# A decoder layer: layer-norm work moved between VectorE and ScalarE, and path exit codes made on TensorE

## The edit

The first norm's statistics are taken one turn earlier (VectorE, GpSimd), and ScalarE applies it at the start of a turn as scale and bias. VectorE's additions of the attention output alternate with the statistics of the second norm; its last four V evacuations alternate with the normalisation. The reduction of squares moves ahead of the additions. The squared norm of a normalised row is made from variance and deviation (a scaled identity times a constant, one matmul) and no longer by squaring the transposed rows and two matmuls. In the path phase the exit code of a pair is the sum of two bf16 matmuls in PSUM; VectorE's `exits` is gone, and the order of its steps changes.

```diff
# GpSimd, attention
-                        inverse_deviation(pool, n, moments_a, eps_a, rstd_a, norm_next)
+                        first_shift(n)
...
                         inverse_deviation(pool, k, moments_b, eps_b, rstd_b)
+                        pool.wait_ge(rstd_b, k + 1)
+                        pool.tensor_tensor(spread_y, moments[:, :, 1], rstd[:, :], ALU.mult).then_inc(spread_y_done, 1)
+                        pool.wait_ge(spread_y_done, k + 1)
+                        pool.tensor_tensor(square_y, spread_y, rstd[:, :], ALU.mult).then_inc(square_y_done, 1)
...
+                def first_shift(n):
+                    inverse_deviation(pool, n, moments_a, eps_a, rstd_a, norm_next)
+                    pool.wait_ge(rstd_a, n + 1)
+                    pool.tensor_tensor(product_a, norm_next[1][:, :, 0], norm_next[2], ALU.mult)\
+                        .then_inc(product_a_done, 1)
+                    pool.wait_ge(product_a_done, n + 1)
+                    apart(pool)
+                    pool.tensor_scalar(shift_a, product_a, -1.0, None, ALU.mult).then_inc(shift_a_done, 1)
# GpSimd and VectorE, the order of turns (n one ahead)
-                turn(None, None, 0)
-                turn(0, None, 1)
-                with pool.Fori(0, NG - 2) as g:
-                    turn(g + 1, g, g + 2)
+                first_shift(0)
+                turn(None, None, 1)
+                turn(0, None, 2)
+                with pool.Fori(0, NG - 3) as g:
+                    turn(g + 1, g, g + 3)
+                turn(NG - 2, NG - 3, None)
# TensorE, distances
-                        for c in range(KC):
-                            ins = pe.matmul(bank(1, b)[:, 0:P], neg_half[:, :], e_buf[:, b, c, :],
-                                            start=False, stop=(c == KC - 1))
-                        ins.then_inc(dist_psum, 1)
+                        pe.matmul(bank(1, b)[:, 0:P], neg_half_d[:, :], e_buf[:, b, 0, :],
+                                  start=False, stop=True).then_inc(dist_psum, 1)
# ScalarE, attention
+                    if n is not None:
+                        act.wait_ge(shift_a_done, n + 1)
+                        if not isinstance(n, int) or n > 0:
+                            act.wait_ge(xnt_psum, n * G)
+                        for b in range(G):
+                            act.activation(xn[:, b, :], x_in[:, b, :], ACT.Identity, bias=shift_a[:, b:b + 1],
+                                           scale=norm_next[2][:, b:b + 1]).then_inc(xn_ready, 1)
...
+                        act.wait_ge(square_y_done, k + 1)
+                        for b in range(G):
+                            act.activation(e_buf[:, b, 0, :], ident[:, :], ACT.Copy, scale=square_y[:, b:b + 1])
                         for b in range(G):
                             act.wait_ge(ynt_psum, k * G + (b + 1))
-                            act.activation(xn_t[:, b, :, :].rearrange("p c n -> p (c n)"), bank(1, b), ACT.Copy)
-                            act.activation(e_buf[:, b, :, :].rearrange("p c n -> p (c n)"), bank(1, b),
-                                           ACT.Square).then_inc(ynt_ready, 1)
+                            act.activation(xn_t[:, b, :, :].rearrange("p c n -> p (c n)"), bank(1, b), ACT.Copy)\
+                               .then_inc(ynt_ready, 1)
# VectorE, attention
-                        dve.wait_ge(x_loaded, n * 32 + 32)
-                        moments_of(dve, n, lambda b: x_in[:, b, :], stats_a, moments_a, norm=norm_next)
+                        first_moments(n)
...
+                        dve.wait_ge(squared, f + 1)
+                        dve.tensor_reduce(head_grid(sum_sq), heads(c1), AX.X, ALU.add).then_inc(sum_sq_done, 1)
                     if k is not None:
                         dve.wait_ge(x_res_ready, k + 1)
-                        for b in range(G):
+                        def add_attention(b):
                             dve.wait_ge(attn_psum, k * G + (b + 1))
                             dve.tensor_tensor(x_res[:, b, :], x_res[:, b, :], bank(1, b), ALU.add)\
                                .then_inc(x1_ready, 1)
-                        moments_of(dve, k, lambda b: x_res[:, b, :], stats_b, moments_b,
-                                   before_tile=lambda b: dve.wait_ge(x1_ready, k * G + (b + 1)))
-                    if f is not None:
-                        evacuate(dve, f, v_buf, b_qv_sb[:, D:2 * D], v_psum, v_ready, range(G))
-                    if k is not None:
-                        normalise(dve, k, lambda b: x_res[:, b, :], lambda b: yn[:, b, :], rstd_b, yn_ready)
-                    if f is not None:
-                        dve.wait_ge(squared, f + 1)
-                        dve.tensor_reduce(head_grid(sum_sq), heads(c1), AX.X, ALU.add).then_inc(sum_sq_done, 1)
+                        def next_attention(b):
+                            if b + 1 < G:
+                                add_attention(b + 1)
+                            dve.wait_ge(x1_ready, k * G + (b + 1))
+                        add_attention(0)
+                        moments_of(dve, k, lambda b: x_res[:, b, :], stats_b, moments_b, before_tile=next_attention)
+                    if f is not None:
+                        evacuate(dve, f, v_buf, b_qv_sb[:, D:2 * D], v_psum, v_ready, range(BANKS))
+                    if k is not None:
+                        dve.wait_ge(rstd_b, k + 1)
+                    for b in range(G):
+                        if k is not None:
+                            dve.tensor_scalar(yn[:, b, :], x_res[:, b, :], moments[:, b, 0:1], rstd[:, b:b + 1],
+                                              ALU.subtract, ALU.mult).then_inc(yn_ready, 1)
+                        if f is not None and b < G - BANKS:
+                            evacuate(dve, f, v_buf, b_qv_sb[:, D:2 * D], v_psum, v_ready, [BANKS + b])
...
                         top_queries(f)
-                    if n is not None:
-                        normalise(dve, n, lambda b: x_in[:, b, :], lambda b: xn[:, b, :], rstd_a, xn_ready,
-                                  norm_next)
+                def first_moments(n):
+                    dve.wait_ge(x_loaded, n * 32 + 32)
+                    moments_of(dve, n, lambda b: x_in[:, b, :], stats_a, moments_a, norm=norm_next)
# path phase, TensorE
+                for m in range(PAIRS):
+                    exits = ps[4 + m % 2][:, 0:2 * P]
+                    pe.wait_ge(up_done, m + 1)
+                    if m > 1:
+                        pe.wait_ge(scan_done, m - 1)
+                    pe.matmul(exits, step_ident, code[:, m % 2, :], start=True, stop=False)
+                    pe.matmul(exits, ones_bf[:, :], steps_2j.rearrange("p i j -> p (i j)"), start=False, stop=True)\
+                      .then_inc(code_psum, 1)
# path phase, VectorE
-                def exits(m):
-                    own = code[:, m % 2, :].rearrange("p (i j) -> p i j", i=2)
-                    dve.wait_ge(up_done, m + 1)
-                    dve.scalar_tensor_tensor(own, own, STEP, steps_2j.unsqueeze(1).to_broadcast([P, 2, P]),
-                                             ALU.mult, ALU.add).then_inc(code_done, 1)
...
-                    dve.tensor_tensor_scan(upper_flat[:, at], upper_flat[:, at], code[:, m % 2, :],
+                    dve.tensor_tensor_scan(upper_flat[:, at], upper_flat[:, at], ps[4 + m % 2][:, 0:2 * P],
                                            0.0, ALU.add, ALU.min).then_inc(scan_done, 1)
...
                     above(2 * m)
                     if m:
-                        stops(m - 1)
+                        ups(m - 1)
                     along(2 * m)
                     if m:
-                        ups(m - 1)
+                        stops(m - 1)
                     above(2 * m + 1)
                     if m:
-                        exits(m - 1)
+                        spread(m - 1)
                     along(2 * m + 1)
-                    if m:
-                        spread(m - 1)
```

More of the change, by code:

```diff
@@ L95, in decoder_layer @@
         head_of_row = sb("head_of_row", [P, HEADS])
-        neg_half = sb("neg_half", [P, P])
+        neg_half_d = sb("neg_half_d", [P, P])
         before = sb("before", [P, P], BF16)
@@ L171, in decoder_layer @@
         ctx_norm = carve(G)
+        product_a, shift_a = carve(G), carve(G)
+        spread_y, square_y = carve(G), carve(G)
         sum_pl = carve(P)
@@ L274, in _ @@
                 step(pool.memset(ones_bf[:, :], 1.0))
-                step(pool.memset(neg_half[:, :], -0.5))
+                step(pool.memset(neg_half_d[:, :], -0.5 * D))
                 step(pool.memset(tiny[:, :], 1e-9))
@@ L314, in decoder_layer @@
         x_res_ready = sem("x_res_ready")
+        product_a_done, shift_a_done = sem("product_a_done"), sem("shift_a_done")
         xnt_psum, xnt_ready = sem("xnt_psum"), sem("xnt_ready")
@@ L344, in decoder_layer @@
         ynt_psum, ynt_ready = sem("ynt_psum"), sem("ynt_ready")
```

(51 more changed lines are left out.)

## The program it belongs to

```python
# x, ctx: 64 sequences x 128 rows x 256
x = x + attention(layernorm(x), wq, bq, wk, bk, wv, bv, wo, bo)
    # 16 heads; a score of each query (norm, entropy, variance) keeps the top 3 to 10 per head
x = x + align(ctx, layernorm(x))
    # per sequence: 128 x 128 Euclidean distances, dynamic time warping cost,
    # backtracked path, rows of ctx added along the path
x = x + moe(layernorm(x), ...)
    # 8 experts, top 2, hidden 512, layer norm and gelu inside, final layer norm
```

## Baseline

| what | value |
|---|---|
| median time of three runs | 1670.76 us (1670.68 to 1673.7) |
| profiled execution, its own time | 1673.24 us |
| its span | 1671.4 us |
| TensorE matmul busy | 1183.0 us, 71% |
| VectorE busy | 1241.0 us, 74% |
| ScalarE busy | 689.7 us, 41% |
| GpSimd busy | 635.5 us, 38% |

### Its profile

One profiled execution on the slowest core, in us unless ns is written; L12 is line 12 of the kernel. 1 busy time (PEld: TensorE's weight loads), 2 busy tenths in 40 slices (PEclk: granted clock), 3 DMA queues, 4 the chain that ended last, 5 costly groups with the idle time before them and its releaser, 6 DMA issues. The chain is left out here.

```text
span 1671.4 us, 26229 instructions
## 1 busy us (share of the span) xinstructions
PE 1183.0 (71%) x6392; PEld 933.7 (56%) x6393; DVE 1241.0 (74%) x3225; ACT 689.7 (41%) x1768; POOL 635.5 (38%) x578
## 2 busy tenths in 40 slices
PE   5589898898998710025664399999999999999000
PEld 4578787787787610024554166667666676666000
DVE  4788878888877549976785377778777787776486
ACT  2266555664665410014443044444444444444132
POOL 4252341531523100003777333333433334334596
PEclk9799999999999765556665699999999999999555
DMA  2304034042141226526763312111121111210595
GB/s 86 101 1 139 30 108 138 0 138 86 52 138 58 82 72 244 173 96 236 253 230 115 99 50 65 52 62 60 60 66 53 61 60 58 66 49 34 206 350 204
DMA packets 130368, 176.78 MB, mean 106 GB/s; under 512 B 11660, under 2 KB 109712, under 8 KB 128016
## 3 DMA queue, kind: packets, MB, share of 16 engines
q1 hardware_dynamic: 117648, 142.53, 26.7%
q0 software_dynamic: 12672, 33.71, 5.4%
HBM read 114.05 MB, written 63.19 MB: 106 GB/s over the span
## 5 line engine op out<-in xcount | busy, mean ns | idle before, releaser
L1550 PE MATMUL bank<-arena 128*128 x1088 | 241.1, 380 | 0.5 <-ACT arena L1578 0.5
L1531 PE MATMUL bank<-arena 128*128 x544 | 240.2, 594 | 0.1
L1550 PEld LDWEIGHTS bank<-arena 128*128 128x128 f32 x1088 | 204.6, 191 | 27.2 <-issue 0.7
L1486 POOL DMA_INDIRECT pair_out_scratch<-arena x136 | 138.0, 1015 | 198.5 <-ACT arena L1585 164.7
L1622 DVE TENSOR_TENSOR arena<-bank,arena 128x512 f32<-128x512 f32 x136 | 94.0, 691 | 142.8 <-PE bank L1531 142.8
L1531 PEld LDWEIGHTS bank<-arena 128*128 128x128 f32 x544 | 103.6, 191 | 116.8 <-issue 115.1
L1184 POOL DMA_INDIRECT slots_scratch<-arena x128 | 123.8, 967 | 78.8 <-issue 72.5
L1572 ACT ACTIVATE arena<-bank 128x256 f32<-128x256 f32 x136 | 45.3, 384 | 244.1 <-PE bank L1521 244.1
L1595 ACT ACTIVATE arena<-arena 128x512 f32<-128x512 f32 x136 | 85.7, 630 | 103.2 <-DVE arena L1643 100.0
L491 PE MATMUL bank<-arena 128*128 128x256 f32 x512 | 118.1, 387 | 9.9 <-DVE arena L390 9.9
L491 PEld LDWEIGHTS bank<-arena 128*128 128x128 f32 x512 | 98.1, 194 | 26.0 <-issue 12.9
(11 more groups left out here) (258 smaller groups left out, 2791.0 us busy)
## 6 DMA issues: line engine op xcount, KB each, us to landing
arena<-slots_scratch SPq DMA_DIRECT2D x136, 129.0 KB, 2.2
arena<-x_dram SPq DMA_DIRECT2D x34, 512.0 KB, 4.4
arena<-ctx_rows_dram SPq DMA_DIRECT2D x32, 512.0 KB, 6.9
arena<-pair_out_scratch SPq DMA_DIRECT2D x32, 512.0 KB, 7.8
x_scratch<-arena SPq DMA_DIRECT2D x14, 1024.0 KB, 7.1
arena<-x_scratch SPq DMA_DIRECT2D x28, 512.0 KB, 8.0
arena<-ctx_cols_dram SPq DMA_DIRECT2D x16, 512.0 KB, 9.4
arena<-w_dram SPq DMA_DIRECT2D x16, 512.0 KB, 10.5
```

The lines of the kernel that those rows point to most:

```text
L1486: pool.indirect_dma_start(out=pair_out[:, :], out_offset=bass.IndirectOffsetOnAxis(ap=dest_now[j][:, u:u + 1], axis=0), in_=y[j][:, u, :], ...
L1531: ins = pe.matmul(ps[u][:, :], xs_t[:, u, c, :], pick(w1_sb, e[u])[:, :, c, :].rearrange("p e n -> p (e n)"), start=(c == 0), stop=(c == K ...
L1550: ins = pe.matmul(ps[4 + u][:, 0:D], h_t[:, u, c, :], pick(w2_sb, e[u])[:, :, c, :].rearrange("p e n -> p (e n)"), start=(c == 0), stop=(c ...
```

## Expected

The prediction took the serial VectorE chain at each attention turn's end to bound the turn. Seven middle turns 38, last turn +4, first -4, path +4 sum to 42 us saved: 1629 us, 1606 to 1650 eight times in ten.

## Measured

The edit saved 0.96% of the run time.

The changed kernel takes 1656.38 us (median of four runs, 1654.17 to 1659.11) against 1672.23 us for the kernel before in the same runs: ratio 0.9904, 95% interval 0.9881 to 0.9926. It is faster by about 16 us; 42 us were forecast, and the time lies above the forecast range.

The account below looks back on a forecast made before the run.

Parts of the forecast that it names:

- seven middle turns: Attention stage: 5.5 us net per turn from shortening VectorE's serial chain at the turn's end, 38 us in all.
- the forecast's gain around that norm: Second norm, per middle turn: about 1.5 us net from statistics in addition gaps, about 2 us from starting before last V evacuations.
- The reduction taken from behind the norm: Middle turn: the 2.27 us reduction of squares leaves the chain and runs where attention additions wait for TensorE.
- Moving the first norm to ScalarE: Middle turn: takes 2.6 us off VectorE's chain; about 3 us return as TensorE's transposes of xn follow the top queries.
- the first group and the last turn: Attention's ends: first turn loses about 4 us, VectorE waiting for the second group's x; last turn adds about 4.
- The path: Path stage: exits leave VectorE, less losses from the new step order; net 0 to 5 us, taken as 4.
- The forecast's two terms: Path stage: 32 exits off VectorE gain 10.6 us; row scan followed at once by its reader loses about 0.15 us, 32 times.
- The deduction for waits on the two matmuls: Path stage: two small matmuls sit between comparison and spread, counted against the gain without a size of their own.
- The strongest way to end slower: Middle turns: VectorE's statistics wait for queued x; a wait 1.5 us above the gain gives 1681 us; slower overall 0.04.

## Afterwards

### Why the prediction was wrong

The direction was right and the size was not: 42 us forecast, about 16 measured, so 26 are missing. A turn is one round of the attention loop, over groups of eight sequences; the gain was to come from seven middle turns (38 us forecast, 15 measured).

**The main cause is that the change moved the second layer norm under a GpSimd product which holds VectorE.** The step that failed is the forecast's gain around that norm: about 2 us per turn for starting it before the last V sums (VectorE's additions that empty the V projections from PSUM), and 1.5 us for statistics put into the gaps between attention additions, with nothing set against it for a longer norm. Of these 3.5 us, from the last attention addition to the norm's end, 0.75 us came. The norm did start 4.3 us sooner after that addition, but took 8.1 us instead of 4.5; the four V sums now among its tiles explain 1.4 us of that. The forecast gave no thought to why the eight-tile block took 4.51 us before, though eight tiles of that shape took 2.67 us elsewhere in the same turn; the other 1.84 us were a wait for GpSimd's 4.51 us multiplication of probabilities and log probabilities. GpSimd starts that product just after the deviation that releases the norm, and the norm that started sooner waited longer: in the changed kernel its second tile takes 4.29 us instead of 0.40, and 4.29 to 4.48 in all seven turns. With that product cut to 8 of 2048 columns the changed kernel took 1626.8 us and a turn 60.7 us instead of 65.2; in the kernel before the same cut took a turn from 67.3 to 65.4. Without the product the change is worth 4.8 us per turn, 33 us in seven turns, near the 38 forecast; with it, 2.1 us and 15. The difference, 18 us, is most of the 23 us that are missing in the turns. It does not show whole in the total: without the product the change is worth 25 us, 9 more than with it, because there the last turn and the phases behind the path came out 8 us worse for the change than with the product.

**It is the meeting and not the load.** With all the work kept, but the product issued ahead of the deviation, the changed kernel took 1637.7 us, though the norm then waited 2.4 us for the deviation: 18.7 of the 26 us came back. The kernel before was not run with this order. The Trainium skill, "SBUF — State Buffer", section "Who interferes with whom", says that GpSimd shares a pair of SBUF ports with VectorE, that a VectorE instruction in a two-port mode, which tensor_scalar can enter, contends for it, as does one with two SBUF inputs against a GpSimd instruction that reads SBUF, and that the later one is blocked for the whole of the other. By that rule a norm tile in that mode is held to the product's end and a V sum with one operand in PSUM is not; the trace agrees: the tile ended 0.16 us after the product, and a V sum during it took 0.42 us, as always. Whether the tiles run in that mode no run shows: they follow each other at 0.33 us (eight in 2.67 us), V sums from PSUM at 0.35 (four in 1.39). That the hold is one of these ports is thus argued; that the product holds the tile is shown.

**The wait also cost time behind it.** The turn lost 4.5 us to the product. The norm was 3.3 us longer with it (8.1 us against 4.8), less than the 3.9 of the hold, because without the hold the V sums wait for TensorE. The other 1.1 us lie between the norm's end and the search for the best queries (5.6 us against 4.5). TensorE idled 1.9 us behind the held tile, and its granted clock was half from 323.2 to 326.5 us of the profile, where it stays full without the product; the first two groups of four distance matmuls fell into that time and took 1.06 and 1.04 us instead of 0.61 each. No run separates the clock from the hold.

**Right: most of the rest of a turn.** The reduction taken from behind the norm was counted at 2.27 us. Without the product that stretch is 2.2 us shorter than before (6.7 to 4.5); with it only 1.1, since VectorE then waited 1.13 us for the score's transpose, which stands behind TensorE's late distances, and 0.42 before. Moving the first norm to ScalarE was forecast as a loss of 0.4 us a turn (2.6 taken away, 3 returned because TensorE's transposes then stand behind the search); between the search and the next products the changed kernel is 0.5 us faster in one middle turn and about 0.2 on average. No run shows the 3 us by themselves.

**Mis-sized: the first group and the last turn.** The first search came 6.8 us later, 4 were forecast. The cause was the one named, VectorE's wait for the second group's x before the first query sums (32.29 us instead of 24.32), but it cost 6.2 us; a second wait of 4.67 us, for the third group's x, added only 0.6, since VectorE waited 4.04 us for ScalarE in that place before. The last turn gave 2.1 us, not 4, and by two rows of the traces 1.8 of these are luck: the making of the selection masks met a GpSimd addition there for less long (3.74 us instead of 5.56; 2.35 is usual).

**The path gave 5.9 us, 4 were forecast.** The forecast's two terms, 10.6 us for the exits and 0.15 us lost 32 times, make 5.8, and a pair of rows took 2.43 us instead of 2.62, 6 us for 32 pairs. The deduction for waits on the two matmuls was not needed: the scan that reads them idled 0.0 us in 32. With VectorE's exits and the old order of steps put back the kernel took 1663.4 us, 7.0 more.

**The strongest way to end slower did not occur.** It was that x, loaded behind three other transfers, would hold VectorE in the middle turns. The statistics start there straight after the reduction ahead of them (293.4 us of the profile), with no wait.

**Open:** the phases behind the path, which the change does not touch, took 2.1 us more. In the six profiles that stretch varies from 940.2 to 945.0 us; it is shortest in the two with the attention phase of before (940.2 and 940.8), and longest in the changed kernel without the product. No run shows why.

### What to carry to other kernels

If a row's mean is above that of the same shape elsewhere, find what stretched it before moving the instruction: a wait hidden inside an instruction's duration is booked as busy time and not as idle time, and here it grew when the instruction started sooner. Before starting a VectorE instruction earlier, lay GpSimd's long instructions over its new place; swapping the order of two on GpSimd, even at the price of a later input, gained 18.7 us here. For a step moved ahead by one turn in a pipeline the first turn's loads need counting too, not the steady state alone: they cost 6.8 us here.

### What the runs showed of the hardware that was not expected

A VectorE tensor_scalar on 256 fp32 elements, 0.40 us alone, took 4.29 us beside a GpSimd tensor_tensor of 4.51 us, and the profile books all of it as busy. The same meeting occurs with two SBUF operands: the selection masks of the last turn took 5.56 us where 2.35 is usual. VectorE reductions and sums with a PSUM operand ran beside the same kind of GpSimd instruction at their usual length (2.23 us beside a product of 3.68, and 0.42). And behind a stall of TensorE of 1.9 us, followed by gaps of 0.2 us, the first two groups of distance matmuls ran at the lower granted clock (1.06 and 1.04 us instead of 0.61); the stretch from the norm's end to the search took 5.6 us against 4.5 in the kernel without the stall.
